# A message stage in four column strips: selections held still, products streamed, a transpose behind them

**Trace summary.** One profiled execution on the slowest core, in us unless ns is written; L12 is line 12 of the kernel. 1 busy time (PEld: TensorE's weight loads), 2 busy tenths in 40 slices (PEclk: granted clock), 3 DMA queues, 4 the chain that ended last, 5 costly groups with the idle time before them and its releaser, 6 DMA issues.

```text
span 607.8 us, 18534 instructions
## 1 busy us (share of the span) xinstructions
PE 569.7 (94%) x4048; PEld 526.9 (87%) x4048; DVE 518.4 (85%) x2281; ACT 426.3 (70%) x1420; POOL 430.5 (71%) x451
## 2 busy tenths in 40 slices
PE   6878799999999999999999999999999999899995
PEld 5768699999989989998899889898988999899994
DVE  6778599998988988889889888898888888789993
ACT  5863777767777777777777777777677777767770
POOL 3743777777777777777777777777777777777760
PEclk9779899999999999999999999999999999899998
DMA  9737444444554455444544454455545544554441
GB/s 294 256 112 234 141 117 130 130 135 124 147 154 142 123 143 153 142 127 142 156 140 123 143 153 144 123 145 153 141 122 149 154 140 122 150 147 131 129 126 39
DMA packets 57933, 87.72 MB, mean 144 GB/s; under 512 B 12166, under 2 KB 39018, under 8 KB 57906
## 3 DMA queue, kind: packets, MB, share of 16 engines
q0 software_dynamic: 19968, 54.55, 32.0%
q1 hardware_dynamic: 37520, 32.22, 17.3%
q10 hardware_dynamic: 418, 0.64, 0.3%
HBM read 71.44 MB, written 9.75 MB: 134 GB/s over the span
## 4 chain that ended last, share of the span: by engine, by line
PE 31%; POOL 22%; issue 14%; DMA 13%; DVE 10%; ACT 4%; DVEq 3%; ACTq 1%; SPq 1%; POOLq 0%
POOL arena L483 22%; PE bank L647 14%; DMA arena<-table,src_i 11%; PE bank L624 11%; ACT arena L830 2%; DVE arena L1099 2%; PE bank L632 2%; ACT room L824 1%; PE bank L536 1%; DVE room L1082 1%; DMA blocks<-in_blocks 1%; DVE neg_mean L930 1%; PE bank L556 1%; PE bank L610 1%; DMA el_parts<-arena 1%
## 5 line engine op out<-in xcount | busy, mean ns | idle before, releaser
L483 POOL DMA_INDIRECT arena<-table,src_i x416 | 401.9, 966 | 132.7 <-issue 113.0
L830 ACT ACTIVATE arena<-arena,y_sb 128x64 f32<-128x64 f32 x1248 | 338.0, 337 | 136.3 <-DMA arena<-table,src_i 124.4
L647 PEld LDWEIGHTS bank<-sel,room 128*128 128x128 f32 x2496 | 309.0, 192 | 10.0 <-DVE room L1082 1.4
L647 PE MATMUL bank<-sel,room 128*128 128x96 f32 x2496 | 308.0, 273 | 1.3 <-DVE room L1082 1.3
L624 PE MATMUL bank<-w,room 100*128 100x256 f32 x832 | 223.7, 392 | 16.7 <-ACT room L824 16.3
L624 PEld LDWEIGHTS bank<-w,room 100*128 100x128 f32 x832 | 148.8, 193 | 42.7 <-ACT room L824 19.8
L1078 DVE TENSOR_TENSOR room<-bank,arena 128x384 f32<-128x384 f32 x208 | 113.9, 548 | 0.0
L1099 DVE TENSOR_TENSOR arena<-arena,bank 128x96 f32 x416 | 101.4, 244 | 4.9 <-PE bank L647 4.2
L1068 DVE TENSOR_TENSOR arena<-arena 128x128 f32<-128x128 f32 x208 | 60.2, 290 | 50.1 <-PE bank L647 22.5
L1071 DVE TENSOR_TENSOR room<-bank,arena 128x256 f32<-128x256 f32 x208 | 86.3, 415 | 0.0
L824 ACT ACTIVATE room<-bank 100x512 f32<-100x512 f32 x104 | 60.0, 578 | 5.0 <-PE bank L610 5.0
(11 more groups left out here) (100 smaller groups left out, 203.3 us busy)
## 6 DMA issues: line engine op xcount, KB each, us to landing
el<-el_parts SPq DMA_DIRECT2D x156, 60.0 KB
arena<-table,src_i POOLq DMA_INDIRECT x416
out_nodes<-x_sb SPq DMA_DIRECT2D x25, 128.0 KB
normed<-arena SPq DMA_DIRECT2D x23, 128.0 KB
normed<-arena SPq DMA_DIRECT2D x92, 32.0 KB
el_parts<-arena SPq DMA_DIRECT2D x9, 240.0 KB, 3.5
x_sb<-in_x SPq DMA_DIRECT2D x2, 768.0 KB, 6.9
table<-arena SPq DMA_DIRECT2D x2, 768.0 KB, 3.8
```

What stands on the lines that cost most here:

```text
L483: nc.gpsimd.indirect_dma_start(g_rows[:, t % SLOTS, :], None, table[:, :], bass.IndirectOffsetOnAxis(src_i[:, t:t + 1], 0)).then_inc(gathe ...
L647: last = nc.tensor.matmul(msg_ps[q % 2][:, tt, g:g + SELS, :], pr[:, block * MUL:block * MUL + P], s, start=True, stop=True)
L830: last = nc.scalar.activation(out[:, m, :], g_rows[:, slot, (1 + m) * MUL:(2 + m) * MUL], ACT.Copy, scale=y(1 + m))
```

**Starting point.**

| | before |
|---|---|
| median of 3 runs | 608.33 us (605.6 to 611.61) |
| the profiled execution's time, and its span | 609.55 us, 607.8 us |
| TensorE matmul busy | 569.7 us (94%) |
| TensorE weight load busy | 526.9 us (87%) |
| VectorE busy | 518.4 us (85%) |
| ScalarE busy | 426.3 us (70%) |
| GpSimd busy | 430.5 us (71%) |
| gathers, first and last start | 62.1 us, 589.5 us |
| mean granted TensorE clock | 0.974 |

**Computes.**

```python
h  = jnp.maximum(_layernorm(x, axis=-1), 0.0)            # then f0, f1 = h @ W / sqrt(deg)
hid = jax.nn.silu(edge_length_embedded @ W_mlp1 / math.sqrt(N_BASIS))
ew = hid @ W_mlp2 / math.sqrt(N_HID)                     # wa, wb, wc, wd: 64 columns each
g0, g1 = f0[edge_src], f1[edge_src]
m0a = wa * g0 * y0[:, None]
m0b = wb * jnp.einsum('eum,em->eu', g1, y1) / math.sqrt(3.0)
m1a = wc[:, :, None] * g0[:, :, None] * y1[:, None, :]
m1b = wd[:, :, None] * g1 * y0[:, None, None]
s_mid = jax.ops.segment_sum(jnp.concatenate([m0a, m0b], axis=1), edge_dst, num_segments=N)
v_mid = jax.ops.segment_sum(jnp.concatenate([m1a, m1b], axis=1), edge_dst, num_segments=N)
# s_mid, v_mid scaled, multiplied by W_lo0, W_lo1 and added to x
```

**Patch.** Per pair of tiles, `strips` now loads 32 columns of selections as weights (16 of each tile, the other 16 zero, so that both tiles add up in one result) and streams 128 or 64 columns of products past them: twelve matmuls into four strips of 32 partitions of one PSUM bank. ScalarE copies the 128x128 result to SBUF (`evict`), TensorE transposes it (`messages`), and VectorE adds 128x64 per tile into four accumulator groups. The adds lag by three pairs instead of two. The edge weights have two PSUM banks instead of four, and the selections a ring of four pairs instead of eight. With four groups the settled nodes are staged by one transfer instead of five, and `finish` needs no transfers ahead of its products. Not shown: the buffers that no longer lie in the zeroed accumulator, the zeroing that goes with them, and the general path for unsorted edges, which these data do not take.

```diff
-GROUPS = 6
+GROUPS = 4
...
-SELS = 6
+SELS = 5
+SEL_W = (2 * SELS + 1) * WIN
+SEL_PAIRS = 4
+STRIP = 2 * WIN
...
 LAG = 2
+ADD_LAG = 3
...
-        ew_ps = [b[:, :].rearrange("p (t f) -> p t f", t=2) for b in bank[2:6]]
-        part_ps = [b[:, 4 * SELS * WIN:] for b in bank[6:8]]
-        msg_ps = [b[:, 0:4 * SELS * WIN].rearrange("p (t g j) -> p t g j", t=2, g=2 * SELS) for b in bank[6:8]]
+        ew_ps = [b[:, :].rearrange("p (t f) -> p t f", t=2) for b in bank[2:4]]
+        strip_ps = [b[:, 0:P] for b in bank[6:8]]
+        msg_ps = [b[:, 0:P].rearrange("p (g t j) -> p g t j", g=GROUPS, t=2) for b in bank[4:6]]
+        part_ps = [b[:, P:2 * P] for b in bank[4:6]]
...
             def finish(t0):
-                sp.wait_ge(acc_ready, 1)
-                sp.dma_start(acc[MUL:P, 2, t0 * P:], acc[0:MUL, 3, t0 * P:]).then_inc(tail_moved, 16)
-                sp.dma_start(acc[0:MUL, 0, t0 * P:], acc[0:MUL, 1, t0 * P:]).then_inc(tail_moved, 16)
                 for t in range(t0, NT):
                     sp.wait_ge(tail_done, t - t0 + 1)
                     sp.dma_start(out[t * P:t * P + P, :], x_sb[:, t, :]).then_inc(rows_out, 16)
...
                     at = nodes_behind(i)
-                    sp.dma_start(stage[:, 0:2, :], acc[:, 4:6, at]).then_inc(moved, 16)
-                    sp.dma_start(stage[0:MUL, 2, :], acc[0:MUL, 1, at]).then_inc(moved, 16)
-                    sp.dma_start(stage[MUL:P, 2, :], acc[MUL:P, 0, at]).then_inc(moved, 16)
-                    sp.dma_start(stage[0:MUL, 3, :], acc[0:MUL, 2, at]).then_inc(moved, 16)
-                    sp.dma_start(stage[MUL:P, 3, :], acc[0:MUL, 3, at]).then_inc(moved, 16)
+                    sp.dma_start(stage[:, :, :], acc[:, :, at]).then_inc(moved, 16)
...
                 g = q // 2
                 if q % 2 == 0:
                     pe.wait_ge(silu_done, i * 4 + (g + 1))
-                if not (isinstance(i, int) and 8 * i + q < 4):
-                    pe.wait_ge(prod_done, i * 8 + (q - 3))
+                if not (isinstance(i, int) and 8 * i + q < 2):
+                    pe.wait_ge(prod_done, i * 8 + (q - 1))
                 elif q == 0:
                     pe.wait_ge(res_done, NT)
                 for tt in range(2):
                     e0 = (q % 2) * 2 * P + tt * P
-                    last = nc.tensor.matmul(ew_ps[q % 4][:, tt, :], hid[:, g % 2, e0:e0 + P], w2[:, :],
+                    last = nc.tensor.matmul(ew_ps[q % 2][:, tt, :], hid[:, g % 2, e0:e0 + P], w2[:, :],
                                             start=True, stop=True)
                 last.then_inc(ew_mm, 1)
 
             def finished_part(i, half):
 
-                pe.wait_ge(moved, i * 80 + 80 * (1 - BEHIND))
+                pe.wait_ge(moved, i * 16 + 16 * (1 - BEHIND))
                 for n in range(2):
                     nc.tensor.matmul(part_ps[half], stage[:, 2 * n + half, :], lo_w[:, 2 * n + half, :],
                                      start=(n == 0), stop=(n == 1))
 
-            def messages(i, q):
+            def strips(i, q):
                 pe.wait_ge(prod_done, i * 8 + (q + 1))
                 pe.wait_ge(sel_ready, i * 8 + (q + 1))
                 if not (isinstance(i, int) and 8 * i + q < 2):
+                    pe.wait_ge(strips_out, i * 8 + (q - 1))
+                for tt, s, k, block, n, at in STRIPS:
+                    w = ((2 * q + tt) % (2 * SEL_PAIRS)) * SEL_W + k * STRIP + WIN * (1 - tt)
+                    pr = prods[:, q % XB, tt, :, :].rearrange("p b u -> p (b u)")
+                    last = nc.tensor.matmul(strip_ps[q % 2][s * STRIP:(s + 1) * STRIP, at:at + n], sel_flat[:, w:w + STRIP],
+                                            pr[:, block * MUL:block * MUL + n], start=(tt == 0), stop=(tt == 1))
+                last.then_inc(strips_mm, 1)
+
+            def messages(i, q):
+                if not (isinstance(i, int) and 8 * i + q < 2):
                     pe.wait_ge(add_done, i * 16 + 2 * (q - 1))
-                if q in (4, 5) and not (isinstance(i, int) and i < BEHIND):
-                    finished_part(i, q - 4)
-                for tt in range(2):
-                    T = 2 * q + tt
-                    pr = prods[:, q % XB, tt, :, :].rearrange("p b u -> p (b u)")
-                    s = sel[:, (T // HALF) % 2, T % HALF, :, :]
-                    for block, g in MESSAGES:
-                        last = nc.tensor.matmul(msg_ps[q % 2][:, tt, g:g + SELS, :], pr[:, block * MUL:block * MUL + P], s,
-                                                start=True, stop=True)
-                last.then_inc(msg_mm, 1)
+                if q in (3, 4) and not (isinstance(i, int) and i < BEHIND):
+                    finished_part(i, q % 2)
+                pe.wait_ge(strips_out, i * 8 + (q + 1))
+                nc.tensor.transpose(bank[4 + q % 2][:, 0:P], evicted[:, q % 2, :], ident[:, :]).then_inc(msg_mm, 1)
 
             def body(i):
                 for c in range(4):
...
 
                         if not (isinstance(i, int) and 8 * i + q < 0):
                             edge_weights(*at_pair(i, q))
+                        if not (isinstance(i, int) and 8 * i + q < ADD_LAG):
+                            messages(*at_pair(i, q - ADD_LAG))
                         if not (isinstance(i, int) and 8 * i + q < LAG):
-                            messages(*at_pair(i, q - LAG))
+                            strips(*at_pair(i, q - LAG))
 
             def finish(t0):
-                keep_warm(WARM_END)
                 pe.wait_ge(acc_ready, 1)
-                for t in range(t0, NT + LEAD):
-                    if t < NT:
-                        if t >= t0 + 8:
-                            pe.wait_ge(tail_done, t - t0 - 7)
-                        for g, group in enumerate((4, 5)):
-                            nc.tensor.matmul(bank[t % 8][:, g * P:g * P + P], acc[:, group, t * P:t * P + P],
-                                             lo_w[:, g, :], start=(g == 0), stop=False)
-                    n = t - LEAD
-                    if n >= t0:
-                        pe.wait_ge(tail_moved, 32)
-                        for g, group in enumerate((0, 2)):
-                            last = nc.tensor.matmul(bank[n % 8][:, g * P:g * P + P], acc[:, group, n * P:n * P + P],
-                                                    lo_w[:, 2 + g, :], start=False, stop=(g == 1))
-                        last.then_inc(tail_mm, 1)
+                for t in range(t0, NT):
+                    if t >= t0 + 8:
+                        pe.wait_ge(tail_done, t - t0 - 7)
+                    for half in range(2):
+                        for n in range(2):
+                            last = nc.tensor.matmul(bank[t % 8][:, half * P:half * P + P], acc[:, 2 * n + half, t * P:t * P + P],
+                                                    lo_w[:, 2 * n + half, :], start=(n == 0), stop=(n == 1))
+                    last.then_inc(tail_mm, 1)
 
             with pe.If(fl == 0):
                 for i in range(BEHIND + 1):
                     body(i)
                 with pe.Fori(BEHIND + 1, ITERS) as i:
                     body(i)
-                for q in (6, 7, 8, 9):
+                for q in range(6, 8 + ADD_LAG):
                     if q < 8:
                         edge_weights(ITERS - 1, q)
-                    messages(ITERS - 1, q - LAG)
+                    messages(ITERS - 1, q - ADD_LAG)
+                    if q < 8 + LAG:
+                        strips(ITERS - 1, q - LAG)
                 finish(ITERS - BEHIND)
             with pe.Else():
                 pe.wait_ge(g_onehots, 1)
...
-            act.wait_ge(el_stored[NE - 2], 16 * PARTS)
-            act.wait_ge(el_stored[NE - 1], 16 * PARTS)
-            act.wait_ge(anyout_ready, 1)
-            zero(TAIL, ACC)
-
...
+            def evict(i, q):
+
+                act.wait_ge(strips_mm, i * 8 + (q + 1))
+                if not (isinstance(i, int) and 8 * i + q < 2):
+                    act.wait_ge(msg_mm, i * 8 + (q - 1))
+                nc.scalar.activation(evicted[:, q % 2, :], strip_ps[q % 2], ACT.Copy).then_inc(strips_out, 1)
...
                         scaled_rows(i, q)
-                    if first:
-                        silu(i, c)
+                        if first and q == 1:
+                            silu(i, c)
+                        if not (isinstance(i, int) and 8 * i + q < LAG):
+                            evict(*at_pair(i, q - LAG))
...
             def select_nodes(i, q):
-                if not (isinstance(i, int) and i == 0):
-                    dve.wait_ge(msg_mm, i * 8 + (q - 7))
+                if not (isinstance(i, int) and 8 * i + q < SEL_PAIRS):
+                    dve.wait_ge(strips_mm, i * 8 + (q + 1 - SEL_PAIRS))
+                at = 2 * (q % SEL_PAIRS)
                 n = [P, 2, WIN]
-                nc.vector.tensor_tensor(sel[:, q // 4, q % 4 * 2:q % 4 * 2 + 2, 1, :], iota[:, 0:WIN].unsqueeze(1).broadcast_to(n),
```

(98 more changed lines are left out.)

**Effect.** Change in run time: -0.4%.

| | before | after |
|---|---|---|
| median time | 608.21 us (605.6 to 612.99, 20 runs) | 605.89 us (604.11 to 608.1, 20 runs) |
| profiled execution: time, span | 609.55, 607.8 us | 604.53, 602.6 us |
| TensorE matmul busy | 569.7 us (94%) | 493.9 us (82%) |
| first and last start of a gather | 62.1, 589.5 us | 60.7, 584.8 us |

The ratio is 0.996, with a 95% interval of 0.9941 to 0.9979: 0.2 to 0.6% faster. TensorE lost 76 us of busy time; the kernel lost 2.3 us.

A forecast was written before the change was run, and what follows sets the result against it. GpSimd's gathers were taken to bound the loop, so it hardly moves from the kernel before (608.21 us); a net gain of some 2 us at the end gives 606 us, range 600 to 620.

The forecast's parts named there:

- The pace of the loop: Edge loop: GpSimd's gathers set the pace, about 2.53 us a pair of tiles, so the loop hardly moves.
- ScalarE's copy fits beside the gathers: Edge loop: ScalarE gets one more copy per pair, which fits beside the gathers; no size given.
- The size of the strips: TensorE, edge loop: 2.1 us a pair in series; overlap leaves about half, 1.0 to 1.1 us.
- The transpose: TensorE, edge loop: two records of a transpose add 0.26 us a pair to the strips.
- The way to the slower side: Edge loop: strips do not overlap, TensorE needs about 0.9 us more per pair, time near 790 us; chance of slower 0.3.
- The tail: End of kernel: two transfers go, 2.4 us of which 1.05 us stays; net gain some 2 us.

**Why the prediction was right.**

**The pace of the loop.** The prediction said that GpSimd's gathers set the pace, because no gap between them is ever longer than 0.3 us, and that TensorE's relief would therefore not show. That is the main cause of the outcome. Per pair TensorE's message work went from 1.48 to 0.94 us, strips and transpose together, and its busy time from 569.7 to 493.9 us; the gathers' stretch went only from 527.4 to 524.1 us and the time from 608.21 to 605.89 us. With the gathers of every second tile left out, the kernel before fell to 585.09 us, with TensorE busy 100 of 100 us; so the gathers bound it, and TensorE came next, at about 2.42 us a pair against 2.54.

**A second floor that the prediction did not see.** It said that ScalarE's copy fits beside the gathers. It does, but only just: the gathers of a pair take 2.52 us in the changed kernel. That kernel with every second gather left out stood at 587.71 us, no better than the old one with the same gathers left out (585.09 us), with no engine busy above 90% of the loop: ScalarE's copy waits for the strips, the next silu stands behind the copy, and the next edge weights wait for the silu, a ring of about 2.45 us a pair. With the silu moved ahead of the copy and half of the gathers the changed kernel took 548.18 us, 37 us less than the old one with half of them; with all gathers the move changed nothing (605.99 us). So the change frees time that this kernel cannot use, twice hidden: first by the gathers, then by its own order on ScalarE. The page "TensorEngine Tiling (Array Packing)" of the Trainium skill warns, under "PSUM Bottleneck", that the copy out of PSUM may become the limit after a fourfold speedup of TensorE. The runs agree in part: with half of the gathers it was the copy's place in the order that bound, not its 0.27 us, since the copy stayed when the silu moved.

**The size of the strips.** The prediction expected strips in different columns of the array to overlap by a factor of two and to take 1.0 to 1.1 us a pair. Measured were 0.66 us; with all strips in the same 32 columns the records took 1.96 us, so four strips overlap by a factor of 3.0. The term was 0.4 us above what was measured, and since the gathers bind it moved nothing. The transpose was counted as two records of 131 ns; it is one record of 0.28 us, close to the 0.26 us of the sum. The Trainium skill, page "TensorE: Matmul & The Clock Gate", Part 3 on packing small matmuls, gives 2.38 times for three column tiles with 512 columns. These runs agree in kind, with a factor of 3.0 for four tiles of 64 and 128 columns on 32-bit data.

**The way to the slower side.** The prediction priced strips that do not overlap at about 790 us. The one execution with all strips in the same 32 columns took 850.11 us. The 2.1 us of the price was close to the measured 1.96 us, and TensorE's busy time grew by 186 us (569.7 to 755.7) where the price had 0.9 us for each of 208 pairs, some 185 us. What the price left out is idle time of TensorE: some 55 us more than in the kernel before.

**The tail, the step that failed.** The prediction expected some 2 us from the end, since two transfers go. Its own terms give less: 2.4 us less the 1.05 us that stays is 1.35 us, with nothing beside it that would make it 2. From the last gather's start to the end it is 18.3 us before and 17.8 us after, 0.5 us less in one execution of each; with the silu moved ahead, which leaves the last products as they are, it is 18.1 us. The transfers went, but between the last strips, copies and adds, with pauses of up to 1.07 us between the matmuls and without the old extra ones, the granted clock fell to 0.50, and the 16 records of the last products took 236 ns each instead of 131. The term that the prediction had at nothing is this slower clock: 1.83 us, since with extra matmuls in the pauses the same records took 1.95 us instead of 3.78. That did not shorten the end by as much: the extra matmuls stood in the way themselves, the clock fell meanwhile all the same, and from the last gather's start to the end it was 17.5 us. That the missing extra matmuls alone lowered the clock is not shown.

**Where the 2.3 us came from.** This stays open. The two profiled executions lie 5.2 us apart, more than the medians: 1.4 us of it is an earlier first gather, 3.3 us a shorter stretch of gathers, 0.5 us the end. The start of the first gather (62.1 and 60.7 us) is spread: in the experiments, which leave the first stage as it is, it lies between 59.9 and 61.5 us. The stretch is shorter since a gather takes 958 ns in the mean instead of 966; it was 956 to 958 ns in the three further variants of the changed kernel that have all gathers. What shortens it was not tested, and the kernel before was profiled only once with all of them. So the forecast number was right, 606 against 605.89 us, but in part by luck: the loop hardly moved, as forecast, the tail term of 2 us was not there in full, and terms that the forecast did not have made up for it.

**What to carry to other kernels.**

Before speeding up an engine that is busy 94% of the time, look for the one that is never kept waiting, even if it is busy only 71%; a run with half of its work left out shows at once how much lies below it. When work is split across engines that run in order, put what others wait for ahead of what itself waits, or the freed time turns into a ring of waits. An end that is cut into short steps on several engines also needs a look at the granted clock of its last matmuls.

**What was unexpected of the hardware.**

The 24 strip records of a pair, each a 32-bit pass of 64 or 128 columns with its own load of 32 weight columns, took 0.65 us together, 27 ns each in the mean; in one strip they took 82 ns each. A gather of one tile kept GpSimd busy for 958 ns and was followed by 0.3 us in which the next was issued, so that 416 of them set the time of the loop with GpSimd busy for 71% of the span. TensorE's granted clock fell from 1.00 to 0.50 at the end of the loop (by 593 us), after a stretch in which the longest pause between its matmuls was 1.07 us.
